# Audio tower: queries' and keys' squares read from SBUF, and the rope's sine products earlier on VectorE

## The chip, the cores and the metric

The kernel runs on one core of a Trainium2 chip. The metric is the device time of one execution in microseconds (us), the median of several runs. A core has five engines with instruction queues of their own: TensorE (PE, matrix products; its weight loads are shown apart as PEld), VectorE (DVE), ScalarE (ACT), GpSimd (POOL) and SyncE (SP, which only issues transfers here). They meet through semaphores.

## The reference

```python
sums = x.reshape(B, Mb, 4, D).sum(axis=2)            # pool 4 frames
h = einsum(concat([sums / 4, fourier_features]), W_tok) + b
# attention on layernorm(h)
q, k, v = split(layernorm(h) @ Wqkv, 3)              # 16 heads of 16
q, k = apply_rope(q), apply_rope(k)                  # x1*cos - x2*sin, x1*sin + x2*cos
q = q / sqrt(sum(q * q, -1) + 1e-6); k = k / sqrt(sum(k * k, -1) + 1e-6)
h = h + softmax(q @ k.T / 4) @ v @ Wo + bo
# mixing on layernorm(h): a linear map made of the sparse frequency weights
h = h + real(ifft(fft(layernorm(h)) @ w_freq)) + bias
```

The input is 64 sequences of 256 frames with 256 features; after pooling, 64 sequences of 64 rows. The rope does not change the length of a head's vector, so the sums of squares may be taken before it.

## The kernel before, in words

The 4096 pooled rows are 32 tiles of 128 rows (two sequences each). Every tile goes through the whole tower; its stages are spread over some ten steps, and in step j each engine works on several tiles at once: `at(a, job)` in the `order` function of an engine runs `job` for tile j + a. The order of the `at` lines is the order of the engine's instructions, written by hand; nothing is scheduled by a program. Steps 10 to 25 are a hardware loop of four steps an iteration (so tiles 8, 12, 16 and 20 reach the scores in a loop's first step); the others are written out.

Products in single precision are three products of rounded halves: ScalarE rounds an operand (`pT_hi`, `hT_hi`, `o_hi`, `h1T_hi`), VectorE takes the rest (`pT_lo`, `hT_lo`, `o_lo`, `h1T_lo`), and `dense` (L672) multiplies.

What one step does, by the names that the text uses:

- TensorE, in order: queries and keys of tile j-1 into PSUM bank 5 (`qk_product`), mixing of tile j-6 (`mix_product`; it waits, among others, for the normalised attention output `o_n` of tile j-3), transposes of the pooled rows of tile j, of normalised queries and keys of j-2 and of `h1` of j-5, values of j-2, the embedding of j (waits for `pT_lo`), the scores of j-2 (L775), the attention projection, two transposes, and the weighted values (L787).
- The scores are written to banks 3 to 6, bank 5 among them. So they wait not only for the masked queries (`q_mask`, L412) but also until nobody needs bank 5 any more for tile j-1: `sin_ok`, set by the sine products. Further waits there are for the exponentials and the final addition of older tiles.
- ScalarE: copy of queries and keys to SBUF (`qk`, L387), then their squares (`sq`, L382), read from the same PSUM bank once the copy is done, `pT_hi` (L351), keys and masked queries (L410, L412), values, `h1T_hi`, the exponentials (L419), `o_hi`, `hT_hi` (L357), and the logarithm, guess and squared guess of the norms (L392 to L405).
- VectorE: `h1`, the norms' steps, `o_n` (L602), normalised queries and keys, `o_lo` (L522), `pT_lo` (L509), final addition `y` (L631), the rope's sine products (L577, two instructions from bank 5 into bank 0), moments, the embedding's addition `h` (L538), `h1T_lo`, statistics, the rope's sum (L586), sums of squares (L555), the epsilon `eps_t` (L550), `hT_lo`.
- POOL: pair sums of the next frames, the inverse standard deviations, residuals, and the rope's cosine products `by_cos` (L274) from the copy in SBUF.

The sine products wait for `sq_ok`, so for the last reader of bank 5 on ScalarE:

```python
def rope_sine(n, m):
    back(dve, qk_n_ok, n, m, 1)
    dve.wait_ge(sq_ok, n + 1)
```

Of the kernel before, what the change touches and what calls it, by code (L numbers as in the profile page):

```python
# [10 lines left out]
ACT = mybir.ActivationFunctionType  # L11
# [16 lines left out]
PAIR = 2  # L28
# [3 lines left out]
def audio_tower(nc, x, w_tok, b_tok, w_qkv, w_o, b_o, w_re, w_im, b_ffn, dft, consts, pos_feat, out):  # L32
# [4 lines left out]
    with ExitStack() as ctx:  # L37
        def sb(name, shape, dt=F32):
            return ctx.enter_context(nc.sbuf_tensor(name, shape, dt))

        def sem(name):
            return ctx.enter_context(nc.semaphore(name))
# [16 lines left out]
        ps_qk = banks[:, 5, :]  # L59
# [46 lines left out]
        sq = sb("sq", [P, PAIR, 2 * D])  # L106
        ss, ss_ln, ss_r0, ss_rs = (sb(n, [P, RING, 2 * H]) for n in ("ss", "ss_ln", "ss_r0", "ss_rs"))
        qk, by_cos, qk_n = (sb(n, [P, PAIR, 2 * D]) for n in ("qk", "by_cos", "qk_n"))
# [30 lines left out]
        v_mm, v_ok, qk_mm, sq_ok, ss_ok = sem("v_mm"), sem("v_ok"), sem("qk_mm"), sem("sq_ok"), sem("ss_ok")  # L139
        ss_ln_ok, ss_r0_ok, ss_r0_sq_ok, ss_nu_ok, ss_rs_ok = (  # L140
            sem(name) for name in ("ss_ln_ok", "ss_r0_ok", "ss_r0_sq_ok", "ss_nu_ok", "ss_rs_ok"))
        qk_ok, cos_ok, sin_ok, rot_ok, qk_n_ok = (
            sem(name) for name in ("qk_ok", "cos_ok", "sin_ok", "rot_ok", "qk_n_ok"))
# [31 lines left out]
        def back(eng, done, n, m, tiles_back):  # L175

            if m >= tiles_back:
                eng.wait_ge(done, n - tiles_back + 1)
# [113 lines left out]
        def _(act):  # L292
# [86 lines left out]
            def squares(n, m):  # L379
                act.wait_ge(qk_ok, n + 1)  # L380
                back(act, ss_ok, n, m, PAIR)
                nc.scalar.activation(sq[:, m % PAIR], ps_qk, ACT.Square).then_inc(sq_ok, 1)  # L382

            def qk_copied(n, m):
                back(act, cos_ok, n, m, PAIR)
# [37 lines left out]
            def order(at):  # L423
                at(-2, norm_guess)
                at(-2, norm_guess_squared)
                at(-1, qk_copied)
                at(-1, squares)
                at(-2, half_copied)
                at(0, pT_high)
                at(-2, keys_queries)  # L430
                at(-2, values)
                at(-3, mixing_high)
                at(-5, h1T_high)
                at(-2, exps)
                at(-3, attn_high)
                at(0, qk_weight_high)
                at(0, hT_high)
                at(0, late_inputs)
                at(0, v_weight_high)
                at(0, freq_masked)  # L440
                at(-3, o_weight_high)
                at(-1, norm_ln)
# [4 lines left out]
        def _(dve):  # L447
# [120 lines left out]
            def rope_sine(n, m):  # L568

                if m == 0:  # L570
                    dve.wait_ge(const_in, 16)
                back(dve, qk_n_ok, n, m, 1)
                dve.wait_ge(sq_ok, n + 1)
                for a in range(2):
                    half = slice(a * HD // 2, (a + 1) * HD // 2)
                    other = slice((1 - a) * HD // 2, (2 - a) * HD // 2)
                    last = nc.vector.tensor_tensor(  # L577
                        ps_rot.rearrange("p (h d) -> p h d", d=HD)[:, :, half],
                        ps_qk.rearrange("p (h d) -> p h d", d=HD)[:, :, other],
                        rope_sin[:, half].unsqueeze(1).to_broadcast([P, 2 * H, HD // 2]), ALU.mult)  # L580
                last.then_inc(sin_ok, 1)
# [52 lines left out]
            def order(at):  # L634
                at(-5, attn_added)
                at(-2, norm_newton)
                at(-3, den_inverse)
                at(-3, attn_normalised)
                at(-2, norm_inverse)
                at(-5, g_statistics)  # L640
                at(-2, normalised)
                at(-4, attn_low)
                at(0, qk_centred)
                at(0, pT_low)
                at(-6, mixed)
                at(-2, half_sums)
                at(-4, o_weight_low)
                at(-1, rope_sine)
                at(-3, mixing_low)
                at(-5, g_moments)  # L650
                at(-1, h_moments)
                at(0, embed)
                at(-5, g_variance)
                at(0, qk_weight_low)
                at(-5, h1T_low)
                at(0, h_statistics)
                at(-1, v_weight_low)
                at(-1, rotated)
                at(-1, square_sums)
                at(-1, qk_epsilon)  # L660
                at(0, hT_low)
                at(0, v_centred)

            run(dve, order)

        @block.tensor
# [214 lines left out]
```

## Time and profile before

| | us |
|---|---|
| median of 3 timed runs (302.05 to 303.29) | 302.3 |
| the profiled execution | 302.08 |
| its span, first to last instruction | 300.5 |
| TensorE busy (matmuls) | 271.6 (90%) |
| TensorE weight loads | 236.2 (79%) |
| VectorE busy | 230.5 (77%) |
| GpSimd busy | 186.2 (62%) |
| ScalarE busy | 182.2 (61%) |

The durations in the text come from the one profiled execution, whose own time stands beside its span. In a row, the first number is the start in us from the span's begin, the second the busy time of the merged instructions; a bracket tells how long the engine stood idle before it and, where the profile could tell, what ended that. "issue" there means that the profile shows no releaser.

### The profile page before, as it was taken

Reading aid. Unit: us, or ns where it says so; the run is one execution under the profiler, and the core shown is the slowest. Engines: PE = TensorE matmul, PEld = TensorE weight load, DVE = VectorE, ACT = ScalarE, POOL = GpSimd, SP = SyncE. Lnnn points to the kernel's source line nnn. Section 1 sums busy time; section 2 is a strip of 40 time slices with the busy share of each in tenths; the row PEclk is TensorE's granted clock in tenths of the full one; section 3 lists DMA queues with packets and bytes.
Section 4 is the critical chain, followed back from the end, with each engine's and each line's share of the span. In section 5 each row is a group of like instructions: output and inputs, shape, how many; then the busy total and the mean of one; then the engine's idle time right before and its main releaser. Section 6 shows DMA issues by size and latency. Waiting matters only on the chain.

```text
span 300.5 us, 12279 instructions
## 1 busy us (share of the span) xinstructions
PE 271.6 (90%) x4506; PEld 236.2 (79%) x4506; DVE 230.5 (77%) x715; ACT 182.2 (61%) x456; POOL 186.2 (62%) x235
## 2 busy tenths in 40 slices
PE   7669878999999899999999999999999999998774
PEld 7349756788888778888887898788888888887663
DVE  0544767888888788788888888898888888888664
ACT  2234386766666556776666766666677666666531
POOL 2465246577777656666677766667666667754322
PEclk9978999999999999999999999999999999999998
DMA  7931221022222222222211222222222200000001
GB/s 255 388 117 72 72 74 70 2 86 63 63 79 72 91 89 92 92 87 87 64 54 74 70 87 87 87 87 87 87 87 89 89 19 23 21 17 17 26 20 52
DMA packets 11553, 24.01 MB, mean 80 GB/s; under 512 B 1340, under 2 KB 7038, under 8 KB 11518
## 3 DMA queue, kind: packets, MB, share of 16 engines
q1 hardware_dynamic: 10032, 22.02, 21.2%
q10 hardware_dynamic: 1486, 1.51, 1.5%
q8 instruction: 23, 0.38, 0.5%
q14 instruction: 12, 0.10, 0.1%
HBM read 19.34 MB, written 4.19 MB: 78 GB/s over the span
## 4 chain that ended last, share of the span: by engine, by line
PE 74%; issue 5%; DVE 1%; ACT 1%; ACTq 0%; DVEq 0%
PE banks L672 45%; PE banks L787 10%; PE banks L678 10%; PE banks L775 7%; PE banks L798 2%; DVE h1T_lo L531 0%; ACT q_mask L412 0%; DVE qk_n L592 0%; ACT qk L387 0%; DVE y L631 0%; DVE o_lo L522 0%; ACT h1T_hi L368 0%; ACT o_hi L362 0%; ACT kT L410 0%; DVE g_mv L619 0%
## 5 line engine op out<-in xcount | busy, mean ns | idle before, releaser
L250 POOL TENSOR_TENSOR h_rs<-eps_t,minus_half 128x1 f32<-128x1 f32 x32 | 17.6, 550 | 77.0 <-DVE eps_t L550 77.0
L672 PE MATMUL banks<-w_hi,hT_hi 128*128 128x512 f32 (+1 forms) x128 | 48.9, 382 | 3.1 <-DVE hT_lo L516 2.0
L387 ACT ACTIVATE qk<-banks 128x512 f32<-128x512 f32 x32 | 19.2, 600 | 51.8 <-PE banks L672 51.8
L419 ACT ACTIVATE e<-banks 128x1024 f32<-128x1024 f32 x32 | 32.9, 1028 | 27.0 <-PE banks L775 27.0
L274 POOL TENSOR_TENSOR by_cos<-qk,const 128x512 f32<-128x512 f32 x32 | 41.1, 1285 | 11.9 <-ACT qk L387 10.7
L231 POOL TENSOR_TENSOR pair_sum<-x_in 128x512 f32<-128x512 f32 x32 | 41.6, 1299 | 5.0 <-DMA x_in<-x 4.9
L672 PE MATMUL banks<-w_lo,hT_hi 128*128 128x512 f32 (+1 forms) x128 | 43.5, 340 | 0.0
L672 PE MATMUL banks<-w_hi,hT_lo 128*128 128x512 f32 (+1 forms) x128 | 43.4, 339 | 0.0
L787 PEld LDWEIGHTS banks<-v_one,e 64*64 64x64 f32 x2048 | 33.1, 134 | 6.7 <-issue 6.6
L787 PE MATMUL banks<-v_one,e 64*64 64x17 f32 x2048 | 36.4, 208 | 1.1 <-issue 0.9
L509 DVE TENSOR_TENSOR pT_lo<-banks,pT_hi 128x256 fp32r<-128x256 f32 x32 | 13.6, 425 | 30.3 <-ACT pT_hi L351 30.3
L775 PE MATMUL banks<-q_mask,kT 32*64 32x128 f32 x1024 | 22.4, 279 | 8.4 <-issue 6.1
L672 PEld LDWEIGHTS banks<-w_hi,hT_hi 128*128 128x128 f32 x128 | 24.3, 190 | 6.8 <-DVE w_lo L449 1.6
L412 ACT ACTIVATE q_mask<-banks,const 128x256 f32<-128x256 f32 x64 | 27.1, 487 | 0.0
L672 PEld LDWEIGHTS banks<-w_hi,hT_lo 128*128 128x128 f32 x128 | 24.3, 190 | 2.9
L775 PEld LDWEIGHTS banks<-q_mask,kT 32*64 32x64 f32 x1024 | 15.6, 131 | 13.9 <-issue 13.6
L678 PE MATMUL banks<-ident,h 128*128 128x128 f32 x128 | 24.9, 276 | 1.5 <-DVE h L538 1.2
L672 PEld LDWEIGHTS banks<-w_lo,hT_hi 128*128 128x128 f32 x128 | 24.5, 192 | 1.6 <-issue 0.2
L267 POOL TENSOR_TENSOR h_bf<-h,bf_rows 128x256 f32<-128x256 f32 x32 | 23.6, 738 | 3.2 <-DVE h L611 3.2
L577 DVE TENSOR_TENSOR banks<-banks,const 128x256 f32<-128x256 f32 x64 | 24.1, 423 | 0.2 <-ACT sq L382 0.2
L262 POOL TENSOR_TENSOR h_bo<-h,bo_rows 128x256 f32<-128x256 f32 x32 | 23.7, 739 | 0.0
L237 POOL TENSOR_TENSOR pooled<-pair_sum 128x256 f32<-128x256 f32 x32 | 23.4, 732 | 0.2
(89 smaller groups left out, 787.7 us busy)
## 6 DMA issues: line engine op xcount, KB each, us to landing
x_in<-x SPq DMA_DIRECT2D x32, 512.0 KB, 3.3
out<-y SPq DMA_DIRECT2D x32, 128.0 KB, 1.7
w_raw<-w_qkv SPq DMA_DIRECT2D x1, 512.0 KB, 4.3
dft_sb<-dft ACTq DMA_DIRECT2D x1, 384.0 KB, 3.4
w_raw<-w_tok ACTq DMA_DIRECT2D x1, 256.0 KB, 4.5
w_raw<-w_qkv SPq DMA_DIRECT2D x1, 256.0 KB, 5.8
w_freq<-w_re ACTq DMA_DIRECT2D x1, 256.0 KB, 8.3
w_raw<-w_o SPq DMA_DIRECT2D x1, 256.0 KB, 8.7
```

The lines of the kernel that those rows point to most:

```text
L231: nc.gpsimd.tensor_tensor(pair_sum[:, m % PAIR], x_in[:, m % RING, 0:2 * D], x_in[:, m % RING, 2 * D:4 * D], ALU.add).then_inc(pair_ok, 1)
L237: nc.gpsimd.tensor_tensor(pooled[:, m % PAIR], pair_sum[:, m % PAIR, 0:D], pair_sum[:, m % PAIR, D:2 * D], ALU.add).then_inc(pooled_ok, 1)
L262: nc.gpsimd.tensor_tensor(h_bo[:, m % RING], h[:, m % RING], bo_rows[:], ALU.add).then_inc(h_bo_ok, 1)
L267: nc.gpsimd.tensor_tensor(h1_bf[:, m % RING], h1[:, m % RING], bf_rows[:], ALU.add).then_inc(h1_bf_ok, 1)
L274: nc.gpsimd.tensor_tensor(by_cos[:, m % PAIR].rearrange("p (h d) -> p h d", d=HD), qk[:, m % PAIR].rearrange("p (h d) -> p h d", d=HD), ro ...
L412: last = nc.scalar.activation(q_mask[:, m % PAIR, :, a, :], ps_qkT[:, 0:C, :], ACT.Copy, scale=head_mask[:, a:a + 1])
L419: nc.scalar.activation(e[:, m % RING].rearrange("p r c a t -> p r (c a t)"), ps_scores.rearrange("p r c a t -> p r (c a t)"), ACT.Exp, sca ...
L577: last = nc.vector.tensor_tensor(ps_rot.rearrange("p (h d) -> p h d", d=HD)[:, :, half], ps_qk.rearrange("p (h d) -> p h d", d=HD)[:, :, o ...
L672: mm = nc.tensor.matmul(ps, a[:, c, :], w[:, c, first:first + width], start=(c == 0 and k == 0), stop=(c == C - 1 and k == 2))
L678: mm = nc.tensor.transpose(ps[:, c, :], src[:, c * P:(c + 1) * P], ident[:])
L775: mm = nc.tensor.matmul(ps_scores[toks, r, c], kT[rows, m % PAIR, c, toks], q_mask[rows, m % PAIR, c, :, toks], start=True, stop=True, til ...
L787: mm = nc.tensor.matmul(ps_av[a * T:(a + 1) * T, q, i, :], e[rows, m % RING, i % R, i // R, a, :], v_one[rows, m % RING, 2 * i + a, :], st ...
```

## The change

Three edits. The squares on ScalarE take their input from the copy in SBUF in place of PSUM. The sine products wait for the copy (`qk_ok`) in place of the squares (`sq_ok`). And in VectorE's order the sine products of tile j-1 stand directly behind `attn_low` (`o_lo`), ahead of `pT_low` and `mixed` (the final addition).

```diff
             def squares(n, m):
                 act.wait_ge(qk_ok, n + 1)
                 back(act, ss_ok, n, m, PAIR)
-                nc.scalar.activation(sq[:, m % PAIR], ps_qk, ACT.Square).then_inc(sq_ok, 1)
+                nc.scalar.activation(sq[:, m % PAIR], qk[:, m % PAIR], ACT.Square).then_inc(sq_ok, 1)
...
                 back(dve, qk_n_ok, n, m, 1)
-                dve.wait_ge(sq_ok, n + 1)
+                dve.wait_ge(qk_ok, n + 1)
...
                 at(-4, attn_low)
+                at(-1, rope_sine)
                 at(0, qk_centred)
                 at(0, pT_low)
                 at(-6, mixed)
                 at(-2, half_sums)
                 at(-4, o_weight_low)
-                at(-1, rope_sine)
                 at(-3, mixing_low)
```

VectorE's instructions in a step of the hardware loop, before (a tile name without its number stands for all its buffers; `banks` is PSUM; h_bf is `h1_bf`):

```order
L592 TENSOR_TENSOR qk_n<-banks,ss_rs 128x512
L522 TENSOR_TENSOR o_lo<-banks,o_hi 128x256
L509 TENSOR_TENSOR pT_lo<-banks,pT_hi 128x256
L631 SCALAR_TENSOR_TENSOR y<-banks,g_rs,h_bf 128x256
L577 TENSOR_TENSOR banks<-banks,const 128x32x8 x2
L619 BN_AGGR g_mv<-g_bn 128x2
L546 BN_AGGR h_mv<-h_bn 128x2
L538 TENSOR_TENSOR h<-banks,pos_rows 128x256
```

and after the change:

```order
L592 TENSOR_TENSOR qk_n<-banks,ss_rs 128x512
L522 TENSOR_TENSOR o_lo<-banks,o_hi 128x256
L577 TENSOR_TENSOR banks<-banks,const 128x32x8 x2
L509 TENSOR_TENSOR pT_lo<-banks,pT_hi 128x256
L631 SCALAR_TENSOR_TENSOR y<-banks,g_rs,h_bf 128x256
L619 BN_AGGR g_mv<-g_bn 128x2
L546 BN_AGGR h_mv<-h_bn 128x2
L538 TENSOR_TENSOR h<-banks,pos_rows 128x256
```

The two sine products (L577) have gone ahead of the pooled low part and the final addition; the moments now follow the final addition directly.

VectorE in the third step of the start, before, where the half sums of the mixing weights (`half_both`, L493) are made once:

```order
L592 TENSOR_TENSOR qk_n<-banks,ss_rs 128x512
L509 TENSOR_TENSOR pT_lo<-banks,pT_hi 128x256
L493 TENSOR_TENSOR half_both<-half,banks 128x2x2x128 x2
L577 TENSOR_TENSOR banks<-banks,const 128x32x8 x2
L546 BN_AGGR h_mv<-h_bn 128x2
```

and after the change:

```order
L592 TENSOR_TENSOR qk_n<-banks,ss_rs 128x512
L577 TENSOR_TENSOR banks<-banks,const 128x32x8 x2
L509 TENSOR_TENSOR pT_lo<-banks,pT_hi 128x256
L493 TENSOR_TENSOR half_both<-half,banks 128x2x2x128 x2
L546 BN_AGGR h_mv<-h_bn 128x2
```

Here the sine products pass the pooled low part and both half sums. The other engines keep their instructions in their order; on ScalarE only the source of the squares differs.

## Rows read from the trace of the kernel before

**Rows 1.** Waits of the weight loads, 60 to 278 us (total us, times, longest)
```profile
PEld banks L775 <- issue: 11.3, 27, 0.6
```
**Rows 2.** Timeline of the weight loads in one tile of the loop
```profile
177.01 0.19 PEld L672 LDWEIGHTS banks<-w_hi,h1T_hi 128*128 128x128 f32 x1
...
179.30 0.19 PEld L672 LDWEIGHTS banks<-w_hi,hT_lo 128*128 128x128 f32 x1
179.51 0.19 PEld L672 LDWEIGHTS banks<-w_hi,pT_hi 128*128 128x128 f32 x1
...
180.73 0.48 PEld L775 LDWEIGHTS banks<-q_mask,kT 32*64 32x64 f32 x32 [0.45 <-issue]
```
**Rows 3.** Timeline of VectorE in the same tile
```profile
177.86 0.42 DVE L522 TENSOR_TENSOR o_lo<-banks,o_hi 128x256 fp32r<-128x256 f32 x1
179.03 0.43 DVE L509 TENSOR_TENSOR pT_lo<-banks,pT_hi 128x256 fp32r<-128x256 f32 x1 [0.75 <-ACT pT_hi L351]
...
179.76 0.75 DVE L577 TENSOR_TENSOR banks<-banks,const 128x256 f32<-128x256 f32 x2
...
180.58 0.39 DVE L538 TENSOR_TENSOR h<-banks,pos_rows 128x256 f32<-128x256 f32 x1
```
**Rows 4.** Timeline of ScalarE in the same tile
```profile
177.49 0.60 ACT L387 ACTIVATE qk<-banks 128x512 f32<-128x512 f32 x1 [1.54 <-PE banks L672]
...
178.62 0.38 ACT L351 ACTIVATE pT_hi<-banks 128x256 fp32r<-128x256 f32 x1
...
179.15 0.85 ACT L412 ACTIVATE q_mask<-banks,const 128x256 f32<-128x256 f32 x2
```
**Rows 5.** Timeline of the weight loads around the scores of tile 3
```profile
56.98 0.19 PEld L672 LDWEIGHTS banks<-w_hi,pT_lo 128*128 128x128 f32 x1
57.30 0.43 PEld L775 LDWEIGHTS banks<-q_mask,kT 32*64 32x64 f32 x29
```
**Rows 6.** Timeline of VectorE there
```profile
56.25 0.75 DVE L577 TENSOR_TENSOR banks<-banks,const 128x256 f32<-128x256 f32 x2
```
**Rows 7.** Forms of the squares and of the weights' rounding (ns: least/median/most)
```profile
L382 ACT ACTIVATE sq<-banks x32: 597/598/602, 18.9 to 276.3; 128x512 f32<-128x512 f32 x32
...
L304 ACT ACTIVATE w_hi<-w_raw x4: 625/630/1049, 5.3 to 43.0; 128x512 fp32r<-128x512 f32 x3, 128x1024 fp32r<-128x1024 f32 x1
```
**Rows 8.** Timeline of VectorE in the tile before that of rows 2 to 4
```profile
172.49 0.39 DVE L538 TENSOR_TENSOR h<-banks,pos_rows 128x256 f32<-128x256 f32 x1
...
174.71 0.14 DVE L550 TENSOR_SCALAR eps_t<-h_mv 128x1 f32<-128x1 f32 x1
...
176.50 0.42 DVE L602 TENSOR_TENSOR o_n<-banks,den_r 128x256 f32<-128x256 f32 x1
```
**Rows 9.** Timeline of ScalarE there
```profile
174.79 0.38 ACT L357 ACTIVATE hT_hi<-banks 128x256 fp32r<-128x256 f32 x1
175.05 0.32 ACT L392 ACTIVATE ss_ln<-ss,eps_t 128x32 f32<-128x32 f32 x1
```
**Rows 10.** Timeline of the weight loads in a tile at the loop's head
```profile
163.34 0.19 PEld L672 LDWEIGHTS banks<-w_hi,hT_lo 128*128 128x128 f32 x1
163.46 0.19 PEld L672 LDWEIGHTS banks<-w_hi,pT_hi 128*128 128x128 f32 x1
...
164.53 0.48 PEld L775 LDWEIGHTS banks<-q_mask,kT 32*64 32x64 f32 x32 [0.30 <-issue]
```
**Rows 11.** Timeline of the weight loads in the start
```profile
31.90 0.48 PEld L775 LDWEIGHTS banks<-q_mask,kT 32*64 32x64 f32 x32 [1.16 <-issue]
```
**Rows 12.** Timeline of VectorE in the start
```profile
29.84 1.28 DVE L493 TENSOR_TENSOR half_both<-half,banks 128x512 f32<-128x512 f32 x2
31.03 0.76 DVE L577 TENSOR_TENSOR banks<-banks,const 128x256 f32<-128x256 f32 x2
```
**Rows 13.** Timeline of POOL in the tile of rows 2 to 4
```profile
178.24 1.29 POOL L274 TENSOR_TENSOR by_cos<-qk,const 128x512 f32<-128x512 f32 x1
179.48 1.28 POOL L231 TENSOR_TENSOR pair_sum<-x_in 128x512 f32<-128x512 f32 x1
```

## The prediction

> **What bounds the kernel now.** I read the page first, then the waits of the weight loads, then one tile of the steady loop on three engines. On the page TensorE is busy for 90% of the span, so a tile can only get shorter where TensorE stops. The waits say where it stops most: weight loads of the scores stood idle for 11.3 us over 27 tiles, 0.42 us each, under the label "issue", that is, with no releaser named [rows 1]. So the cause has to be found from the times of the rows. In the tile shown, the scores' loads start at 180.73 after a stop of 0.45 us [rows 2]. Of the things they wait for, the masked queries were written by 180.00 [rows 4], long before. The rope's sine products end at 180.51 [rows 3], 0.22 us before the start. In the 22 tiles of this kind the distance to the end of the sine is nearly always 0.18 to 0.23 us, while that to the masked queries varies. I take the sine to be the releaser, with two more waits passed after it. The counter-proof is tile 3, which runs before any final addition exists: there the sine products start right behind the pooled low part and end at 57.00 [rows 6], the last load of the embedding ends at 56.98 + 0.19 = 57.17 and the scores start at 57.30 [rows 5]: a stop of 0.13 us instead of 0.42.
>
> Why is the sine late? VectorE has ended the low part of the attention output at 178.28, and then stands idle for 0.75 us until ScalarE has rounded the pooled rows; it does their low part, the last addition, and only then the sine [rows 3]. The copy of queries and keys, which the sine could follow, ended at 178.09 [rows 4].
>
> **The change, part by part.** *The sine moves into the idle time.* Its two products take 0.75 us [rows 3]. After the change they may start when the copy is done (178.09) and the low part ahead of them is (178.28), so from about 178.20, since neighbours overlap by some 0.08, to 178.95. The pooled low part starts at 179.03 now, 0.03 behind its rounding [rows 3, 4], and so need not be later. The fit is tight: it uses the whole of the 0.75 us. The scores then wait no longer for the sine, and their stop falls from 0.42 to the 0.13 of tile 3: 0.29 us in 22 tiles. What waits behind the sine on VectorE (pooled low part, final addition, both moments) keeps its time, and the new wait for the copy stands behind a low part that ends later than the copy anyway. No instruction and no transfer is added.
>
> *The squares read SBUF.* They run on ScalarE between the copy and the rounding of the pooled rows. From PSUM they take 598 ns; the nearest operation of that size from SBUF, the rounding of a weight block, takes 630 [rows 7]. So 0.03 us more. The rounding starts when the squares are done, the low part 0.03 behind it, and the embedding's weight load 0.05 behind that (179.46 to 179.51) [rows 2, 3], so this 0.03 lies on TensorE's path in the loop as it is now. The row bounds it above at 32 ns; below at nothing, if writing fp32r is what made the weight block slower. The Trainium skill (Perfetto Trace Analysis, "Optimizing Scalar/DVE Operations") speaks against this part of the change: an access costs ScalarE 93 ns in SBUF and 51 in PSUM, so by it I would charge some 0.04 us a tile, about 1 us over the run. The sum goes by the row.
>
> *What is late next.* With the stop gone, one way round is products, scores, exponentials, head output, rounded rows, products again: all of it comes 0.29 - 0.03 = 0.26 us earlier. But a second loop has no scores in it: the statistics of the new tile, the queries' and keys' norms, and the buffers that TensorE waits for. I follow it from one embedding addition to the next [rows 2, 3, 8, 9]. Addition at 172.49 to the end of the epsilon at 174.85: 2.36. To the logarithm on ScalarE at 175.05: 0.20. Through the norms' first guess, its square and VectorE's first step on it to the end of the normalised attention output at 176.92, all in order on VectorE: 1.87. To TensorE's mixing loads at 177.01, which wait for that: 0.09. To the next addition at 180.58: 3.57. Together 8.09, the present tile. Moving the sine shortens none of this work. It has two slacks. The logarithm stands behind the rounded rows on ScalarE, which come earlier; a hand-over as short as 0.05 to 0.07 would do in place of 0.20, so 0.13. And the last piece contains TensorE's wait for the pooled low part: the load before ends at 179.49 and the embedding's starts at 179.51 [rows 2], where in the tile at the loop's head, with no such wait, it starts 0.07 ahead of that end (163.53 to 163.46) [rows 10]; so 0.08. This loop can therefore give 0.08 (only the second slack) to 0.21 (both). I take 0.21, since the logarithm starts as ScalarE comes to the end of the rounded rows ahead of it (175.17, with the usual overlap), not as the epsilon lands; the bounds for a tile are 0.08 and 0.29.
>
> *Tiles at the loop's head.* One tile in four of the loop (4 in all) loses time elsewhere, in loop overhead, and its stop before the scores is 0.30 [rows 10]: 0.30 - 0.13 = 0.17 each.
>
> *The start.* The first scores stand idle for 1.16 us until 31.90 [rows 11]: VectorE does the pooled low part, the two half sums until 31.12, and the sine from 31.03 to 31.79 [rows 12]. With the sine ahead of all these, in idle time, the scores need the half sums, so they start some 0.67 us earlier. Nothing (if later waits of the start-up swallow it) to 1.2 us (if a similar stop of 0.69 in tile 2 goes too) are the bounds; I take 0.7.
>
> **The sum.** 22 x 0.21 = 4.6; 4 x 0.17 = 0.7; start 0.7: 6.0 us. The profiled execution took 302.08 us (span 300.5), so 296.1; it lies 0.2 below the median of the three timed runs, so I forecast a median of **296.3 us**.
>
> **The rivals.**
> - *The whole stop goes.* The norm loop has more slack than I see: 26 tiles gain up to 0.29 (7.5), the start 0.7: **294.1**. For it: many of the hand-overs that I call needed are only seen as they fall now. Against: the mixing loads follow their releaser by 0.09 already.
> - *The norm loop is tight.* The logarithm cannot come earlier: 22 x 0.08 + 0.7 + 0.7 = 3.2, **299.1**. For it: 0.20 us may be what this hand-over to ScalarE takes, and the mixing loads follow their releaser closely. Against: the logarithm follows the end of ScalarE's rounding, which comes earlier by as much as the scores do.
> - *The stop isn't the sine's.* The label "issue" is right, and TensorE's own wait and register handling takes 0.42 us. Then only the dearer squares remain: 26 x 0.03 = 0.8, **303.1**, a no-change. Against: tile 3 does the same with a stop of 0.13.
> - *Slower: the sine holds up the pooled low part.* It now stands ahead of it, runs beside POOL's cosine products, which start at 178.24 and last 1.29 us, and has no slack. If VectorE were held until these end at 179.53 [rows 13], the sine would end at 180.28 and the pooled low part, with the embedding 0.05 behind it, come 1.25 us late; less the 0.29 saved that is 0.96 in 26 tiles, 25 us, **327**. It decides as soon as the hold is over about 0.26 us a tile. For it: the two engines start within 0.15 us of each other on the same tile of queries and keys. Against: the sine runs inside POOL's pair sums now (179.48 to 180.76) [rows 13] and takes 0.75 us there; and it reads its rows from PSUM.
>
> **How the numbers follow.** My case (295 to 298) has 0.50, the whole stop 0.18, the tight norm loop 0.16, no effect 0.10, slower 0.06. A measurement of this kernel can tell about 0.5% (1.5 us) from no change. The first three cases are faster by more than that, so 0.84; same 0.10, slower 0.06. The range takes in the first three with the bounds of the start, 294.0 to 299.8: it ends short of no effect and of slower, 0.16 together.
>
> **What the profile afterwards would show.** Right: weight loads of the scores idle about 0.13 us a tile where it was 0.42; sine directly behind the low part of the attention output, at 0.75 us; hardly any idle time of VectorE before the pooled low part; squares at 0.63 us; a tile of 7.85 to 7.9 us; and small new stops of TensorE ahead of the mixing or the transposes of normalised queries and keys, where the norm loop takes over. Wrong: a stop before the scores that stays (not the sine's), an embedding that waits for the pooled low part by more than now (the fit was too tight), or a sine longer than 0.75 us.

## The result and the profile after

The changed kernel takes **292.69 us** (median of 4 runs, 292.60 to 293.27) where the kernel before took 302.18 (4 runs, 301.45 to 303.29): a ratio of 0.969 [0.966, 0.972], 9.5 us faster. The forecast was 296.3 with a range from 294.0 to 299.8. The direction was right; the gain was more than half as large again as forecast, and the time lies below the range. The profiled execution after took 293.27 us, its span 291.7.

From the page, the busy time of each engine:

```profile
PE 271.7 (93%) x4506; PEld 234.0 (80%) x4506; DVE 232.4 (80%) x715; ACT 186.0 (64%) x456; POOL 185.2 (63%) x235
```

TensorE's matrix products are busy as long as before (271.6 us), in a span 8.8 us shorter. So what went from the span is idle time of TensorE. The waits of its weight loads, 60 to 270 us (total us, times, longest; waits up to 0.15 us are not listed):

```profile
PEld banks L672 <- issue: 11.0, 56, 0.5
PEld banks L787 <- issue: 4.6, 27, 0.2
PEld banks L775 <- issue: 0.5, 1, 0.5
```

The 27 stops ahead of the scores, 11.3 us [rows 1], are gone from this list but for one. The smaller stops at `dense` (L672), ahead of the mixing among others, were there before too, 37 with 8.5 us, and are now 56 with 11.0. One tile of the loop (of the same kind as in [rows 2 to 4]), first the weight loads:

```profile
180.08 0.19 PEld L672 LDWEIGHTS banks<-w_hi,h1T_hi 128*128 128x128 f32 x1 [0.17 <-issue]
...
182.34 0.19 PEld L672 LDWEIGHTS banks<-w_hi,hT_lo 128*128 128x128 f32 x1
182.49 0.19 PEld L672 LDWEIGHTS banks<-w_hi,pT_hi 128*128 128x128 f32 x1
...
183.07 0.19 PEld L672 LDWEIGHTS banks<-w_hi,pT_lo 128*128 128x128 f32 x1
183.39 0.45 PEld L775 LDWEIGHTS banks<-q_mask,kT 32*64 32x64 f32 x32
```

VectorE, from the addition of the tile before to that of this tile:

```profile
175.71 0.42 DVE L538 TENSOR_TENSOR h<-banks,pos_rows 128x256 f32<-128x256 f32 x1 [0.53 <-PE banks L672]
...
177.95 0.14 DVE L550 TENSOR_SCALAR eps_t<-h_mv 128x1 f32<-128x1 f32 x1
178.14 0.42 DVE L516 TENSOR_TENSOR hT_lo<-banks,hT_hi 128x256 fp32r<-128x256 f32 x1
...
179.58 0.42 DVE L602 TENSOR_TENSOR o_n<-banks,den_r 128x256 f32<-128x256 f32 x1
...
180.94 0.41 DVE L522 TENSOR_TENSOR o_lo<-banks,o_hi 128x256 fp32r<-128x256 f32 x1
181.28 0.76 DVE L577 TENSOR_TENSOR banks<-banks,const 128x256 f32<-128x256 f32 x2
182.01 0.42 DVE L509 TENSOR_TENSOR pT_lo<-banks,pT_hi 128x256 fp32r<-128x256 f32 x1
...
183.50 0.42 DVE L538 TENSOR_TENSOR h<-banks,pos_rows 128x256 f32<-128x256 f32 x1 [0.52 <-PE banks L672]
```

ScalarE over the same stretch:

```profile
177.73 0.38 ACT L357 ACTIVATE hT_hi<-banks 128x256 fp32r<-128x256 f32 x1
178.13 0.32 ACT L392 ACTIVATE ss_ln<-ss,eps_t 128x32 f32<-128x32 f32 x1
...
181.07 0.63 ACT L382 ACTIVATE sq<-qk 128x512 f32<-128x512 f32 x1
181.61 0.37 ACT L351 ACTIVATE pT_hi<-banks 128x256 fp32r<-128x256 f32 x1
```

The sine products now end at 182.04, 1.35 us before the scores (before: 0.22). The stop before the scores is 183.39 - (183.07 + 0.19) = 0.13. The pooled low part starts 0.03 behind its rounding (181.98 to 182.01), as before, so the sine does not hold it up. A new thing is the 0.52 us that VectorE waits in front of the embedding's addition, which before followed the moments without a gap [rows 3]. The squares, by form:

```profile
L382 ACT ACTIVATE sq<-qk x32: 630/632/637, 19.0 to 267.2; 128x512 f32<-128x512 f32 x32
```

They take 632 ns where they took 598 [rows 7].

**Where the time went.** From the first scores to the last it was 253.27 us in the profile before and 243.68 after, 9.59 less; taken from one tile's scores to the next:

| tiles | before | after | gain in all |
|---|---|---|---|
| 1 to 3 (all of it in tile 2: 9.05 to 8.53) | 25.40 | 24.87 | 0.5 |
| 19 normal tiles (4-7, 11, 13-15, 17-19, 21-28) | 8.10 on average | 7.80 | 5.6 |
| 4 tiles at the loop's head (8, 12, 16, 20) | 8.26 on average | 8.08 | 0.7 |
| 9 and 10 | 8.90 + 8.72 | 7.79 + 8.10 | 1.7 |
| 29 to 31 | 23.39 | 22.39 | 1.0 |

What lies behind the last scores is equal (15.3 us). The first scores of this one profile came later, 32.65 where they had come at 31.90 [rows 11]; in three more profiles of the change they came at 30.86, 31.46 and 31.04, in two more of before at 31.42 and 32.62. The medians are 31.25 and 31.90: a gain of 0.65, with a spread between profiles of one kernel that is larger (the last section says what it goes with).

### The profile page after: what moved, and what is told of

It is laid out like the page before. It is cut to its first block, busy times and chain, and to the rows that moved or that the text cites. A ratio compares the mean times of both kernels' runs of the same rounds, so it can differ in the third digit from the quotient of the medians.

```text
span 291.7 us, 12279 instructions
## 1 busy us (share of the span) xinstructions
PE 271.7 (93%) x4506; PEld 234.0 (80%) x4506; DVE 232.4 (80%) x715; ACT 186.0 (64%) x456; POOL 185.2 (63%) x235
## 4 chain that ended last, share of the span: by engine, by line
PE 77%; issue 2%; DVE 1%; ACT 1%; DVEq 0%
PE banks L672 46%; PE banks L678 11%; PE banks L787 11%; PE banks L775 6%; PE banks L798 2%; DVE h1T_lo L531 0%; ACT q_mask L412 0%; DVE qk_n L592 0%; DVE y L631 0%; DVE o_lo L522 0%; ACT h1T_hi L368 0%; ACT o_hi L362 0%; DVE g_mv L619 0%; DVE g_bn L615 0%; DVE g_ve L623 0%
## 5 line engine op out<-in xcount | busy, mean ns | idle before, releaser
L672 PE MATMUL banks<-w_hi,hT_hi 128*128 128x512 f32 (+1 forms) x128 | 48.8, 381 | 3.2 <-DVE hT_lo L516 2.0
L672 PE MATMUL banks<-w_hi,hT_lo 128*128 128x512 f32 (+1 forms) x128 | 43.4, 339 | 0.0
L672 PE MATMUL banks<-w_lo,hT_hi 128*128 128x512 f32 (+1 forms) x128 | 43.3, 338 | 0.0
L672 PEld LDWEIGHTS banks<-w_hi,hT_hi 128*128 128x128 f32 x128 | 24.2, 189 | 6.8 <-DVE w_lo L449 1.6
L577 DVE TENSOR_TENSOR banks<-banks,const 128x256 f32<-128x256 f32 x64 | 24.2, 424 | 5.3 <-ACT qk L387 5.2
L538 DVE TENSOR_TENSOR h<-banks,pos_rows 128x256 f32<-128x256 f32 x32 | 13.5, 423 | 18.4 <-PE banks L672 18.4
L672 PEld LDWEIGHTS banks<-w_hi,hT_lo 128*128 128x128 f32 x128 | 24.2, 189 | 2.8
L672 PEld LDWEIGHTS banks<-w_lo,hT_hi 128*128 128x128 f32 x128 | 24.5, 191 | 1.4
L672 PE MATMUL banks<-w_hi,h1T_hi 128*128 128x256 f32 x64 | 19.1, 298 | 3.8 <-issue 2.1
```

What stands on the lines that cost most here:

```text
L577: last = nc.vector.tensor_tensor(ps_rot.rearrange("p (h d) -> p h d", d=HD)[:, :, half], ps_qk.rearrange("p (h d) -> p h d", d=HD)[:, :, o ...
L672: mm = nc.tensor.matmul(ps, a[:, c, :], w[:, c, first:first + width], start=(c == 0 and k == 0), stop=(c == C - 1 and k == 2))
```

## The experiments

Four groups, each on one chip together with the kernel before (medians 301.85, 302.35, 301.82 and 302.44). The letters are those of the quoted texts, each of which says what they stand for; A is the prediction's account. "Tile" is the distance from one normal tile's scores to the next; the rows shown are of the 18th or 19th tile after the first.

### The order without the source, and the source without the order

The order alone: the sine moves, but the squares read PSUM as before, and the sine waits for them (against the change):

```diff
-                nc.scalar.activation(sq[:, m % PAIR], qk[:, m % PAIR], ACT.Square).then_inc(sq_ok, 1)
+                nc.scalar.activation(sq[:, m % PAIR], ps_qk, ACT.Square).then_inc(sq_ok, 1)
...
-                dve.wait_ge(qk_ok, n + 1)
+                dve.wait_ge(sq_ok, n + 1)
```

> Sine products stand ahead of the pooled low part as in the change, but the squares still read PSUM and the sine still waits for them. Theory A (the sine fits the idle time only because it need not wait for the squares): the sine starts 0.6 us later in each tile, the pooled low part and the embedding come about 0.6 us later than in the changed kernel, scores no longer held; some 0.55 us a tile over the changed kernel, 305 to 309 us, slower than before (302.2). Theory B (the place in the order alone brings the gain, the wait is free): 292.5 to 293.5.

Measured: 303.92 us, ratio 1.0065 [1.0043, 1.0088], tile 8.22. VectorE and then the weight loads:

```profile
179.16 0.76 DVE L577 TENSOR_TENSOR banks<-banks,const 128x256 f32<-128x256 f32 x2 [0.40 <-ACT sq L382]
179.83 0.42 DVE L509 TENSOR_TENSOR pT_lo<-banks,pT_hi 128x256 fp32r<-128x256 f32 x1
```

```profile
180.30 0.19 PEld L672 LDWEIGHTS banks<-w_hi,pT_hi 128*128 128x128 f32 x1 [0.38 <-DVE pT_lo L509]
```

The sine waits 0.40 us for the squares, the pooled low part behind it comes late, and the embedding's loads stop for 0.38. So the order alone is a loss, though a smaller one than the 305 to 309 us expected (0.43 us a tile over the change, for some 0.55). The prediction's slower rival, that the sine holds up the pooled low part, was there, though the hold came from the squares and not from POOL.

The source alone: squares from SBUF and the sine waiting for the copy, with the sine in its old place (against before):

```diff
-                nc.scalar.activation(sq[:, m % PAIR], ps_qk, ACT.Square).then_inc(sq_ok, 1)
+                nc.scalar.activation(sq[:, m % PAIR], qk[:, m % PAIR], ACT.Square).then_inc(sq_ok, 1)
...
-                dve.wait_ge(sq_ok, n + 1)
+                dve.wait_ge(qk_ok, n + 1)
```

> Squares read SBUF and the sine waits for the copy only, but the sine stays behind the final addition. Theory A (the place in VectorE's order held the scores): the sine starts as late as before, so nothing gained, and the squares cost 0.03 us a tile: 302.2 to 303.2. Theory B (the wait for the squares held it): 293 to 297.

Measured: 302.47, 1.0028 [1.0007, 1.0050], tile 8.11. VectorE and the weight loads:

```profile
178.64 0.42 DVE L509 TENSOR_TENSOR pT_lo<-banks,pT_hi 128x256 fp32r<-128x256 f32 x1 [0.78 <-ACT pT_hi L351]
...
179.37 0.75 DVE L577 TENSOR_TENSOR banks<-banks,const 128x256 f32<-128x256 f32 x2
```

```profile
180.31 0.48 PEld L775 LDWEIGHTS banks<-q_mask,kT 32*64 32x64 f32 x32 [0.42 <-issue]
```

The stop before the scores is the old one; VectorE idles 0.78 instead of 0.75 before the pooled low part. That is the price of the dearer squares: some 0.03 us a tile, 0.6 us in all (0.2 to 1.5 by the interval). Neither half of the change gains anything; only both together do. What the order needs is the shorter wait: behind the copy, the sine need not stand for the 0.6 us of the squares, and reading SBUF makes that wait safe, since bank 5 then has no reader on ScalarE but the copy. Whether the squares had to leave PSUM for it is not shown: the sine only reads bank 5, so the scores could have been given a wait for the squares of their own, and no run has that.

### Is the sine the releaser?

The sine between its old and new place, behind the pooled low part but ahead of the final addition:

```diff
                 at(-4, attn_low)
-                at(-1, rope_sine)
                 at(0, qk_centred)
                 at(0, pT_low)
+                at(-1, rope_sine)
                 at(-6, mixed)
```

> Changed kernel, but the sine stands behind the pooled low part and ahead of the final addition. The scores are still not held (sine ends about 0.4 us earlier than before the change). The final addition, moments and the embedding's addition come later, the last by 0.15 to 0.2 us. Theory A (the loop of statistics and norms, which begins with that addition, sets the tile): 7.79 + 0.17, so 296 to 298 us. Theory B (way over the scores sets it): 292.5 to 293.5.

Measured: 299.90, 0.9932 [0.9902, 0.9961], tile 8.03: a miss on the slow side. VectorE and the weight loads:

```profile
178.24 0.76 DVE L577 TENSOR_TENSOR banks<-banks,const 128x256 f32<-128x256 f32 x2
178.90 0.47 DVE L631 SCALAR_TENSOR_TENSOR y<-banks,g_rs,h_bf 128x256 f32<-128x256 f32 x1
```

```profile
179.50 0.48 PEld L775 LDWEIGHTS banks<-q_mask,kT 32*64 32x64 f32 x32 [0.34 <-issue]
```

The sine ends at 179.00, the scores start 0.50 later, too late to be released by it; but the final addition ends at 179.37, and the scores follow by 0.13. The scores wait for it too, as the list of their waits ahead of the prediction says. So with the sine ahead of it, the final addition sets the scores. The change works because both come before the embedding has ended (in the change `y` starts at 182.35 and ends at 182.82, the embedding's loads end at 183.26).

### What sets the tile at 7.79?

By the prediction, the norms' way round (A). If so, an earlier epsilon shortens the tile. The sums of squares and the epsilon earlier on VectorE (against the change):

```diff
-                at(-5, g_moments)
-                at(-1, h_moments)
+                at(-1, square_sums)
                 at(0, embed)
+                at(-1, h_moments)
+                at(-5, g_moments)
+                at(-1, qk_epsilon)
...
-                at(-1, square_sums)
-                at(-1, qk_epsilon)
```

> Changed kernel, with the sums of squares and the epsilon moved ahead on VectorE: the sums into the idle time before the embedding's addition, moments and epsilon right behind it. Theory A (the loop of statistics and norms sets the tile of 7.79 us now: small stops of TensorE ahead of mixing and of the transposes of normalised queries and keys): these stops go, tile 7.65 to 7.72, 289 to 291 us. Theory B (the way over scores, exponentials and products sets it, or TensorE itself): tile stays 7.79, 292.5 to 293.3.

Measured: 294.50, 0.9734 [0.9691, 0.9777], tile 7.83. The weight loads:

```profile
180.39 0.19 PEld L672 LDWEIGHTS banks<-w_hi,h1T_hi 128*128 128x128 f32 x1
...
183.83 0.45 PEld L775 LDWEIGHTS banks<-q_mask,kT 32*64 32x64 f32 x32
```

The stop ahead of the mixing is gone, and the tile is no shorter: 0.04 longer, most likely as `h1T_lo`, now behind the epsilon, ends at 185.19, 0.05 ahead of the transposes of the attention output that wait for it. By A the tile should have come down to 7.65 to 7.72. The norms' way from the epsilon on has 1.5 us to spare here (epsilon done at 184.71, logarithm at 186.27, behind ScalarE's rounded rows), so something else takes as long. But the late `h1T_lo` is a cost that this edit brought in itself, and no run has the sums early alone with `h1T_lo` in its place; what that would gain is not shown.

The other way round, through the exponentials and ScalarE's rounded rows: transposes of the rows ahead of those of the attention output on TensorE, and their rounding likewise on ScalarE:

```diff
+                at(0, h_transposed)
                 at(-3, attn_transposed)
-                at(0, h_transposed)
...
+                at(0, qk_weight_high)
+                at(0, hT_high)
                 at(-3, attn_high)
-                at(0, qk_weight_high)
-                at(0, hT_high)
```

> Changed kernel, with the transposes of the new rows ahead of those of the attention output on TensorE, and the rounding of the new rows ahead of that of the attention output on ScalarE: the rounded rows come about 0.25 us earlier in each tile. Theory C (only the way over scores, exponentials and rounded rows to the products sets the tile of 7.79 us): the stop of 0.10 ahead of the products shrinks, tile 7.65 to 7.72, 289 to 291 us. Theory D (the loop of statistics and norms is just as long, since VectorE reaches the rest of the rows with only 0.05 us idle): at most 0.05 us a tile, 291.5 to 293 us.

Measured: 292.45, 0.9699 [0.9635, 0.9764], tile 7.77, while the change itself, on the same chip, took 292.11, 0.9673 [0.9632, 0.9713], tile 7.79. VectorE and the weight loads:

```profile
176.34 0.14 DVE L550 TENSOR_SCALAR eps_t<-h_mv 128x1 f32<-128x1 f32 x1
176.40 0.41 DVE L516 TENSOR_TENSOR hT_lo<-banks,hT_hi 128x256 fp32r<-128x256 f32 x1
```

```profile
178.46 0.19 PEld L672 LDWEIGHTS banks<-w_hi,h1T_hi 128*128 128x128 f32 x1 [0.23 <-issue]
```

The rows' low part no longer waits for its rounding, but stands right behind the epsilon, and the stop ahead of the mixing is larger, not smaller. So the norms' way, epsilon, logarithm, attention output, mixing, is what is left. Both together, that is, this edit and on VectorE, against the change, an earlier epsilon with `h1T_lo` in its old place:

```diff
-                at(-5, g_moments)
-                at(-1, h_moments)
+                at(-1, square_sums)
                 at(0, embed)
-                at(-5, g_variance)
+                at(-5, g_moments)
...
+                at(-1, h_moments)
+                at(-5, g_variance)
...
+                at(-1, qk_epsilon)
...
-                at(-1, square_sums)
-                at(-1, qk_epsilon)
```

> The same as the run with the rows first, and the sums of squares and the epsilon earlier on VectorE, with the low part of h1 kept in its place. Both ways round a tile are shortened. Theory D (both are 7.79 long, so both have to be shortened): tile 7.62 to 7.72, 288 to 291 us. If TensorE's own work is 7.79: 292.5 to 293.5.

> The changed kernel itself once more, for the spread between executions: 292.7 us again, tiles of 7.79. If the late start of the first profile was chance (TensorE at its lower clock for longer), the first scores come about 0.6 us earlier than there, near 31.3 to 32 us; the stops of tiles 9 and 10 at the entry of the hardware loop (0.8 and 0.6 us beyond a normal tile before, 0 and 0.3 after) are seen to vary or not.

Measured: 290.80, 0.9628 [0.9564, 0.9692], tile 7.73. So the rows first give 0.02, and the sums early on top of them another 0.04. That both ways round are about equally long at 7.79 is seen in the rows of the change: where VectorE takes the rows' low part (178.14), the epsilon has ended at 178.09 and ScalarE's rounding at 178.11. But tile 2 took 11.16 us instead of 8.5, which ate all that the other tiles gained: from the first scores to the last it was 243.96 us, and 243.49 in the change on the same chip.

One more about the price of the squares: behind the rounding of the pooled rows on ScalarE, where they would not be ahead of the embedding.

```diff
-                at(-1, squares)
                 at(0, pT_high)
+                at(-1, squares)
```

> Changed kernel, with the squares behind the rounding of the pooled rows on ScalarE, so that their 0.63 us no longer stand between the copy and that rounding. The embedding then waits for the sine on VectorE instead of the squares on ScalarE. If the dearer squares cost the 0.03 us a tile that the embedding's loads come late: 291.8 to 292.5. If the pooled low part, now bound by the sine's end, comes no earlier: 292.5 to 293.2.

Measured: 294.99, 0.9771 [0.9730, 0.9811], slower than either case expected; normal tile 7.80, but up to 8.16 and 7.96 at and behind the loop's head. ScalarE:

```profile
180.41 0.38 ACT L351 ACTIVATE pT_hi<-banks 128x256 fp32r<-128x256 f32 x1 [0.29 <-PE banks L678]
180.69 0.62 ACT L382 ACTIVATE sq<-qk 128x512 f32<-128x512 f32 x1
```

The rounding now has to wait for its transposes, 0.29 us, and keys, masked queries and the rest of ScalarE's work stand behind the squares. A normal tile gets no shorter, so no price of the squares is seen in it; as other work came later with the same edit, it is not shown that there is none.

### Tile 2, and tiles 9 and 10

The two ways shortened, again, beside the change and beside two more profiles of the kernel before:

> The version with the rows first and the sums early again, beside the changed kernel on the same chip: tile 7.73, 1 to 2 us below the changed kernel (290 to 291.5).

> The changed kernel on the same chip: tile 7.79, 291.5 to 293 us; first scores between 30.8 and 32.7 us, with the length of TensorE's low clock in the start.

> The kernel before once more, for a second profile: normal tiles of 8.09 us, a stop of 0.42 ahead of the scores, 0.18 from the end of the sine. If the stops of tiles 9 and 10 (8.90 and 8.72 us in the first profile) belong to the kernel, they are there again; if they are chance, those tiles take 8.1 to 8.3.

> A third profile of the kernel before, for the same question: tiles 9 and 10 at 8.9 and 8.7 us again, or at 8.1 to 8.3.

Measured: both ways 291.81, 0.9665 [0.9629, 0.9702]; change 291.78, 0.9660 [0.9626, 0.9695]: no faster, where 1 to 2 us were expected. The two runs of before took 301.30 and 303.35. Tile 2 of both ways took 11.17 us again. Its weight loads:

```profile
41.93 0.29 PEld L678 LDWEIGHTS banks<-ident,h 128*128 128x128 f32 x2 [1.87 <-DVE h L538]
42.98 1.80 PEld L787 LDWEIGHTS banks<-v_one,e 64*64 64x64 f32 x64 [0.33 <-issue]
```

and the same loads of the weighted values in the change:

```profile
42.20 1.02 PEld L787 LDWEIGHTS banks<-v_one,e 64*64 64x64 f32 x64 [0.17 <-issue]
```

With the rows' transposes first, TensorE stands still for 1.87 us until the addition of the rows is done, and then the 64 weighted values take 1.80 instead of 1.02. From 39 to 52 us the granted clock is 0.74 there and 1.00 in the change: a part of that stretch at 1.2 GHz, behind a stop of TensorE. Neither way alone does this: tile 2 took 8.53 with the rows first, where the same loads stop for 1.33 us, and 8.63 with the sums early; both kept a granted clock of 1.00 there. So the order is used only from tiles 4 and 5 on (the edits of the two ways as before, each `at` for tiles from 4 or 5 in its new place and for earlier ones in its old):

```diff
+                at(0, from_tile(5, h_transposed))
                 at(-3, attn_transposed)
-                at(0, h_transposed)
+                at(0, up_to_tile(5, h_transposed))
```

> The version with both ways round a tile shortened, but only from tile 4 on; the start keeps the changed kernel's order (there the earlier sums held up the embedding's addition, TensorE stood for 1.7 us and fell to its lower clock, and tile 2 took 11.2 us in place of 8.5). If both ways limit the changed kernel's tile equally: tile 7.73 and nothing lost in the start, 1.5 to 3 us below the changed kernel, 288.5 to 290.5. If the tile's gain is given back elsewhere: 291.5 to 292.5.

> The changed kernel on the same chip as the two others, for their comparison: 291.5 to 293 us, tile 7.79.

Measured: **288.99** (288.69 to 290.09), 0.9568 [0.9535, 0.9601]; the change beside it 291.53 (291.14 to 292.51), 0.9653 [0.9620, 0.9686]. Their runs do not overlap: this version beats both kernels. Its tile is 7.73, tile 2 is 8.53 as in the change.

The busy time of the engines from 60 to 268 us (60 to 278 before): length, PE, PEld, DVE, ACT, POOL, granted clock, DMA share, GB/s. Before, after, and this version:

```profile
60.00:278.00 218.00, 208.55 (x3640) 183.53 (x3633) 183.48 (x587) 145.30 (x373) 150.15 (x186) 1.00 0.21 71
```

```profile
60.00:268.00 208.00, 206.43 (x3651) 179.49 (x3644) 184.50 (x584) 147.96 (x371) 148.72 (x186) 1.00 0.23 74
```

```profile
60.00:268.00 208.00, 207.07 (x3696) 183.14 (x3697) 186.99 (x589) 147.18 (x375) 149.71 (x186) 1.00 0.22 74
```

TensorE's idle time there was 218.00 - 208.55 = 9.45 us; it is 1.57 after the change and 0.93 in the best version. That is no lower bound of the time. From the scores of tile 4 to those of tile 29, the same work, before and in this version:

```profile
65.34:270.13 204.79, 196.47 (x3450) 173.07 (x3450) 172.46 (x551) 136.98 (x350) 141.07 (x175) 1.00 0.22 74
```

```profile
64.10:258.10 194.00, 193.54 (x3451) 171.39 (x3451) 174.72 (x551) 137.02 (x351) 141.55 (x175) 1.00 0.23 78
```

It takes 10.79 us less, where only 8.32 were idle: the busy time of the same products shrank as well, by 2.93. So the little idle time that is left does not say that an order of instructions has nothing more to gain.

Tiles 9 and 10 lost time in all three profiles of before (8.90 and 8.72, 8.91 and 8.46, 8.91 and 8.73), in the first steps of the hardware loop; in four of the change they took 7.79 to 7.80 and 7.79 to 8.10. The loop beginning four steps later, in the kernel before (none of the three cases named came as it stands):

```diff
-        FIRST = RING - MIN_AHEAD
+        FIRST = 2 * RING - MIN_AHEAD
```

> The kernel before with the hardware loop starting one turn later (step 14 in place of 10), the four steps written out. If the stops of tiles 9 and 10 (0.8 and 0.4 to 0.6 us) belong to the entry of the loop, they move to tiles 13 and 14 and the time stays 301.5 to 302.5. If they belong to those tiles, they stay. If the time falls by 1 to 1.5 us, they were a matter of the loop's first turn alone.

Measured: 305.61, 1.0117 [1.0065, 1.0169], slower than before, by 1.2%. The stop of 1.10 us in the weight loads of tile 9 before:

```profile
103.28 0.19 PEld L672 LDWEIGHTS banks<-w_hi,h1T_hi 128*128 128x128 f32 x1 [1.10 <-issue]
```

in the change, at the same place:

```profile
101.25 0.19 PEld L672 LDWEIGHTS banks<-w_hi,h1T_hi 128*128 128x128 f32 x1 [0.17 <-issue]
```

and with the loop later, in the middle of the weighted values ahead of tile 10's scores:

```profile
111.26 0.20 PEld L787 LDWEIGHTS banks<-v_one,e 64*64 64x64 f32 x7 [2.00 <-issue]
```

Tile 9 is normal there (8.08), tile 10 takes 10.13 and tile 25 9.36. The stop did not move to the loop's new first steps (tiles 13 and 14 took 8.08 and 8.09); it stands inside a sequence of equal instructions, where nothing of the program waits. So these stops change with where the loop begins. They change with VectorE's order too: with the order alone tiles 9 and 10 took 8.22 and 8.22, like all others of that run, and with the source alone 8.63 and 8.20. That TensorE's instructions arrive late there is an idea that no run here shows; the cause stays open, and with it why the change gains here.

## Why the prediction came out too small

- **The sine is the releaser: right.** The stop went from 0.42 to 0.13 us, the value that tile 3 had shown [rows 5]; with the order alone, where the sine stands early too, it was also 0.13 or 0.14, and with the source alone it stayed.
- **The sine fits into the idle time: right.** It takes 0.76 us, and the pooled low part stands 0.03 behind its rounding. What made it fit is the wait for the copy: with the wait for the squares the same order loses 0.43 us a tile against the change. The fit was put down to a low part "that ends later than the copy anyway"; the low part now ends at 181.35, the copy ended at 181.04.
- **Squares from SBUF: right in size** (632 ns for an estimated 630; the source alone cost 0.6 us in all). Whether a normal tile of the changed kernel pays for them is not shown. The Trainium skill's figures (Perfetto Trace Analysis, "Optimizing Scalar/DVE Operations": 93 ns for SBUF, 51 for PSUM) gave an estimate of 0.04; the forms say 0.034, a little less.
- **What is late next: the term that was mis-sized.** The step that failed was "This loop can therefore give 0.08 (only the second slack) to 0.21 (both). I take 0.21"; measured is 0.30, 8.09 to 7.79. The same pieces, before and after: addition to the end of the epsilon 2.36 and 2.38; to the logarithm 0.20 and 0.04; to the end of the attention output 1.87 and 1.87; to the mixing loads 0.09 and 0.08; to the next addition 3.57 and 3.42. So the hand-over to ScalarE gave 0.16, not 0.13, and the last piece 0.15, not 0.08. Of that, 0.09 lies between the mixing and the embedding's loads (2.50 to 2.41), which the prediction had seen, and 0.06 between these and the addition (1.07 to 1.01), which it had not: the addition stood in VectorE's queue behind the sine and the moments, without a gap, and now VectorE waits 0.52 us for TensorE instead. "Moving the sine shortens none of this work" left out that the sine was part of this way round itself. Even so, 0.30 in all 22 tiles would have made the sum 8.0 and the time 294.3, still in the range; what took it below are the tiles that follow.
- **The bounds.** 0.29 a tile was the upper one, the whole stop; 0.30 is that, within rounding. The rival "the whole stop goes" (294.1) was the nearest of all cases, with a chance of 0.18. Against it I held that the mixing loads follow their releaser closely; they still do, and there are stops ahead of them, as named, but this way round and the one through the exponentials became about equally long at 7.79, not at the 7.88 that a gain of 0.21 meant. The range's lower end, 294.0, does not follow from its own bounds either: 302.3 less 7.5 for the tiles and 1.2 for the start is 293.6, still above the measured time. And "a tile can only get shorter where TensorE stops" does not hold in full: from tile 4 to tile 29 the best version gained more than all idle time of before.
- **Tiles 2, 9, 10, 29 and 30: at nothing in the sum, or taken for normal.** The stop in tile 2 went (0.5 us); it stood in the bounds of the start alone. The two stops in tiles 9 and 10 give another 1.7, of which 0.4 is what two normal tiles would have given by the forecast; no step of the prediction spoke of them. That the change was to gain here could not be read from its mechanism, and why it did stays open. In tile 29 the stop before the scores went from 0.57 to 0.13; tile 30 varies between profiles of one kernel (7.55 to 7.86 before, 7.43 to 7.77 after).
- **Loop head and start: right.** 0.7 us in four tiles, as forecast; the stop before the first scores went from 1.15 or 1.16 in all three profiles of before to 0.59 in all four of the change: 0.57 for 0.7 forecast. That the medians of the first scores say 0.65 is luck, as they vary by more.
- **The other rivals.** No effect and the tight norm loop fell with the tile at 7.79. The hold by POOL did not happen: the sine ran from 181.28 beside the cosine products, which started at 181.30 and took 1.29, and took 0.76 us.

In sum, what came on top of the 6.0 us: the mis-sized term's 1.6 in 19 tiles (0.30 for 0.21), 1.3 from tiles 9 and 10, 0.5 from tile 2, 0.8 from tiles 29 and 30 (1.0, where one normal tile's 0.21 was counted). With that 10.2; the four comparisons of medians say 9.5, 10.2, 10.0 and 10.9.

## What to carry to other kernels

When a stop is to go, look at the next way round for the very instruction that is moved: a chain of hand-overs that looks tight may contain the queue that the change shortens. List every tile by its own time first, so that those with a stop of their own are not counted as normal ones. The idle time of the bounding engine shows where there is room, but it is no bound. And a dearer instruction (34 ns here) can be worth it if it shortens what another engine must wait for: copy once, let the other readers take the copy, and put the work that waited into idle time; neither half alone gained here. Move an order that pays in the steady loop only there, and look at the first tiles by themselves.

## What was not expected of the hardware

- The first scores' time goes with the clock just before them. The stretch from 24 to 28 us in four profiles of the change, in the order of the first scores at 30.86, 31.04, 31.46 and 32.65 (columns as above, the granted clock third from the end):

```profile
24.00:28.00 4.00, 4.00 (x32) 3.75 (x31) 2.64 (x8) 2.13 (x6) 2.69 (x4) 1.00 0.30 121
```

```profile
24.00:28.00 4.00, 4.00 (x27) 3.74 (x27) 1.73 (x6) 1.71 (x6) 2.29 (x4) 0.89 0.05 17
```

```profile
24.00:28.00 4.00, 4.00 (x23) 3.69 (x23) 1.70 (x7) 1.52 (x5) 2.06 (x4) 0.76 0.19 74
```

```profile
24.00:28.00 4.00, 4.00 (x19) 3.72 (x19) 2.32 (x7) 0.75 (x3) 1.93 (x3) 0.62 0.37 127
```

  The longer TensorE works at 1.2 GHz in these four us, the later the scores. The three profiles of before have 0.92, 0.85 and 0.68 there, with first scores at 31.42, 31.90 and 32.62: at a like clock some half a us later than the change. A gain of that size in the start is not to be read from two profiles that differ in the clock.
- Stops of 1.1 and 2.0 us without a releaser in the profile, which change their places when only the loop's first step does, and are absent when only VectorE's order changes.
- A lateness of weight loads that costs nothing. From the first load of the queries' and keys' product to the mixing it is 1.40 us in the change (178.68 to 180.08), with the stop of 0.17, and 1.27 with the sums early (179.12 to 180.39), without it; to the scores it is 4.71 us in both. The loads run ahead of the matrix products (in the second case the next mixing load follows by 0.23 us instead of 0.11), and so a stop of the loads need not be one of the products.
